# The down product of a pair moves to the front of the next round on TensorE

## The edit

TensorE's round loses the down product of its last pair, and the next round opens with it. The order of TensorE's products stays the same; the branch and the register loads now stand between gate and up of the last pair and its down product, where they stood behind that down product. The loads of a round fall from 12 to 11 registers, those ahead of the last three pairs from 8 to 5. The other engines' programs are as they were.

```diff
-                def pairs(at, count, turn):
-
-                    e = experts_of(at, count + 4)
+                def pairs(at, count, turn, first=False):
+
+                    e = experts_of(at + 1, count + 3)
                     for v in range(count):
+                        if not first or v:
+                            down(at + (v - 1), (v - 1) % 2, e[v])
                         turn_hid(at + v, v % 2)
                         if turn is not None:
                             turn_x(v, v % XRING, turn + 16 * (v // XRING))
-                        gate_up(at + (v + 2), v % 2, e[4 + v])
-                        down(at + v, v % 2, e[2 + v])
+                        gate_up(at + (v + 2), v % 2, e[3 + v])
...
-                pairs(0, PEELED, nth(4))
+                pairs(0, PEELED, nth(4), True)
...
                 last = NPAIR - 1
-                e = experts_of(last - 2, 8)
+                e = experts_of(last - 2, 5)
+                down(last - 3, (last - 3) % 2, e[1])
                 turn_hid(last - 2, last % 2)
                 gate_up(last, last % 2, e[4])
                 down(last - 2, last % 2, e[2])
```

## The program it belongs to

```python
x = x + 0.5 * ffn(layernorm(x))
x = x + attn(layernorm(x))
x = x + 0.5 * ffn(layernorm(x))

def ffn(flat):                      # 32 experts, 4 of them for each token, I = 128
    scores = sqrt(softplus(flat @ router_w.T))
    idx = top_k(scores + expert_bias, 4)
    p = normalised scores of the chosen experts
    out = sum over experts of p * (silu(clip(flat @ wg.T)) * clip(flat @ wu.T)) @ wd.T
    return out + the same product of one shared expert
```

## Where the time went without the edit

| what | value |
|---|---|
| median time of 3 runs | 462.4 us |
| the profiled execution | 461.38 us, span 459.6 us |
| TensorE matmul busy | 383.4 us, 83% |
| VectorE busy | 303.2 us, 66% |
| ScalarE busy | 199.7 us, 43% |
| GpSimd busy | 185.8 us, 40% |
| down product, line 552 | 252 matmuls, 75.4 us |
| transpose of hid, line 547 | 126 matmuls, 35.2 us, 9.2 us idle before it, released by "issue" |
| mean granted TensorE clock | 0.919 |

### Its profile

One profiled execution on the slowest core, in us unless ns is written; L12 is line 12 of the kernel. 1 busy time (PEld: TensorE's weight loads), 2 busy tenths in 40 slices (PEclk: granted clock), 3 DMA queues, 4 the chain that ended last, 5 costly groups with the idle time before them and its releaser, 6 DMA issues.

```text
span 459.6 us, 7847 instructions
## 1 busy us (share of the span) xinstructions
PE 383.4 (83%) x2244; PEld 300.2 (65%) x2245; DVE 303.2 (66%) x825; ACT 199.7 (43%) x586; POOL 185.8 (40%) x202
## 2 busy tenths in 40 slices
PE   6995999999999708887999999867899999999900
PEld 6685787887877507353568657736688887777700
DVE  5489466677777659977116506588566767777737
ACT  1305366665545215446523433224366665455321
POOL 4027655523666527451002000125755531666625
PEclk9897699999999958989899999987699999999965
DMA  7973386550222272000000100010222210222284
GB/s 251 404 284 119 88 287 212 165 177 34 82 85 86 81 272 93 1 1 0 0 0 1 46 0 1 1 47 0 81 83 74 82 50 13 88 83 81 92 324 145
DMA packets 19418, 46.14 MB, mean 100 GB/s; under 512 B 3648, under 2 KB 7872, under 8 KB 19392
## 3 DMA queue, kind: packets, MB, share of 16 engines
q1 hardware_dynamic: 13248, 29.03, 18.0%
q0 software_dynamic: 6144, 16.79, 11.2%
HBM read 34.27 MB, written 11.53 MB: 100 GB/s over the span
## 4 chain that ended last, share of the span: by engine, by line
PE 66%; DVE 16%; DMA 5%; issue 5%; POOL 5%; ACT 2%; SPq 0%; DVEq 0%; POOLq 0%; ACTq 0%
PE bank L538 25%; PE bank L552 12%; PE bank L653 6%; PE bank L660 5%; DVE x_tok L1173 4%; PE bank L632 4%; PE bank L547 4%; PE bank L522 3%; DMA arena<-y_rows 3%; POOL arena L372 3%; PE bank L434 3%; DVE arena L996 2%; DMA arena<-n_rows,x_row 1%; DVE arena L1197 1%; PE bank L455 1%
## 5 line engine op out<-in xcount | busy, mean ns | idle before, releaser
L538 PE MATMUL bank<-w_gu,arena 128*128 x504 | 133.6, 389 | 0.2 <-ACT arena L784 0.2
L538 PEld LDWEIGHTS bank<-w_gu,arena 128*128 128x128 f32 x504 | 87.6, 194 | 11.7 <-ACT arena L784 1.0
L389 POOL DMA_INDIRECT y_rows<-arena,y_row x64 | 62.3, 973 | 62.5 <-DVE arena L1131 59.7
L381 POOL DMA_INDIRECT arena<-n_rows,x_row x64 | 62.1, 971 | 45.1 <-PE bank L522 38.5
L1111 DVE TENSOR_SCALAR arena<-bank 128x256 f32<-128x256 f32 x126 | 53.5, 425 | 38.8 <-PE bank L538 36.7
L1131 DVE SCALAR_TENSOR_TENSOR arena<-arena,again,bank 128x256 f32 x126 | 60.5, 480 | 25.4 <-PE bank L552 24.1
L552 PE MATMUL bank<-w_d,arena 128*128 x252 | 75.4, 381 | 0.7 <-ACT arena L788 0.7
L792 ACT ACTIVATE arena<-arena 128x128 f32<-128x128 f32 x126 | 39.0, 310 | 75.4 <-DVE arena L1111 75.2
L434 PE MATMUL bank<-upper,ones 128*128 128x128 bf16 x506 | 38.1, 246 | 20.0 <-DVE var_eps L1191 15.0
L362 POOL TENSOR_TENSOR rstd<-var_eps,neg_half 128x4 f32<-128x4 f32 (+1 forms) x11 | 11.6, 1060 | 104.1 <-DVE var_eps L964 92.2
L552 PEld LDWEIGHTS bank<-w_d,arena 128*128 128x128 f32 x252 | 47.5, 190 | 8.5 <-ACT arena L788 2.2
(11 more groups left out here) (154 smaller groups left out, 481.9 us busy)
## 6 DMA issues: line engine op xcount, KB each, us to landing
w_gu<-in_wgu SPq DMA_DIRECT2D x16, 512.0 KB, 6.5
arena<-y_rows SPq DMA_DIRECT2D x16, 512.0 KB, 5.5
w_d<-in_wd SPq DMA_DIRECT2D x16, 256.0 KB, 7.4
n_rows<-n_tok SPq DMA_DIRECT2D x4, 512.0 KB, 5.9
w_sq<-in_wsq SPq DMA_DIRECT2D x5, 256.0 KB, 2.7
x_tok<-in_x SPq DMA_DIRECT2D x2, 512.0 KB, 4.1
arena<-n_rows,x_row POOLq DMA_INDIRECT x64, 2.8
w_key<-in_wkey SPq DMA_DIRECT2D x2, 512.0 KB, 3.7
```

Of the source, the lines that this page charges most:

```text
L381: nc.gpsimd.indirect_dma_start(out=xs[:, s % XRING, :], out_offset=None, in_=n_dram, in_offset=bass.IndirectOffsetOnAxis(ap=x_row[:, s:s + ...
L389: nc.gpsimd.indirect_dma_start(out=y_dram, out_offset=bass.IndirectOffsetOnAxis(ap=y_row[:, s:s + 1], axis=0), in_=y_all[:, s, :], in_offs ...
L538: mm = pe.matmul(bank[2 + u][:, 0:2 * I], xsT[:, u, k, :], w_gu[:, bass.ds(e, 1), k, :], start=(k == 0), stop=(k == KD - 1))
```

## Timing with the edit

The kernel now needs 7.1% more time.

The changed kernel takes 494.81 us, the median of 4 runs (494.01 to 495.9), against 462.17 us before: a ratio of 1.071, with a 95% interval of 1.068 to 1.0741. The profiled execution took 495.9 us, with a span of 494.2 us, 34.6 us more than the 459.6 us before.

The account below looks back on a forecast made before the run. TensorE bounds the loop. Plain rounds win nothing; 0.3 us for six edges of rounds turning x and 0.2 us twice before the last pairs make 2 us in all: 460.5 us, range 457 to 464.5.

Parts of the forecast that it names:

- With one load fewer (I estimate 0.1 us) and a little issue time the down product starts near 126.9: At a plain round's edge: loads begin behind gate and up, so the down product starts near 126.9 instead of 126.48.
- where I had 1.66 us: At a plain edge of the changed kernel: time from hid ready at 125.24 to the down product at 126.9.
- The rival that I named: TensorE's shallow queue starts loads late: down product 0.9 us late, 0.4 us more at sixteen edges, 468 us; slower: 0.23.
- My slower side: The whole kernel getting slower, chance 0.23; its strongest way was TensorE's shallow queue, 468 us.
- the order of the products is unchanged: In TensorE's loop: the order of the products stays, only where the loads start moves.
- TensorE's own loss about halves: At a round's edge: TensorE's own loss falls from 0.98 to about 0.4 us.
- VectorE's edge eats that: Plain rounds: VectorE's edge follows the add delayed by the down product, about 1.2 us, near today's loss; no win.
- a gain of 0.3 us at each of the six edges: Rounds that also turn x: longer pairs hide both edges better, 0.3 us for six edges.
- The other small gain: Ahead of the last pairs: the shorter load saves 0.2 us, twice.
- the mechanism that I counted on: At round edges: TensorE's loads start behind gate and up instead of after the last down product; 2 us in all.

## Afterwards

### Why the prediction was wrong

The forecast was 460.5 us, with a range of 457 to 464.5 us; the kernel takes 494.81 us, on the other side and far outside.

**The step that failed: "With one load fewer (I estimate 0.1 us) and a little issue time the down product starts near 126.9".** I read the move from 12 registers at `at` to 11 at `at + 1` as one register less, worth 0.1 us, a figure for which I had no row. It was another kind of load. The 11 registers begin four bytes behind a multiple of 16 bytes, and a load of them takes 2.64 us where one of 12 took 0.86 us before. Every edge of the loops pays for that: from hid, the gating product, to the down product made from it, it took 4.01 us where I had 1.66 us. This is the main cause, and it is shown from three sides. With the changed program's order and the old load of 12 the kernel took 462.88 us. With the old order and the new load of 11 it took 505.96 us. With the changed program and the table moved so that the same 11 numbers start on a multiple of 16 bytes it took 467.96 us.

The lengths of the loads follow a simple account. From a shifted start each further register costs 0.22 to 0.24 us: 10, 11 and 12 registers took 2.41, 2.65 and 2.87 us. From a multiple of 16 bytes four registers together cost about as much as one: 8 (ahead of the first four pairs) took 0.60 us and 12 took 0.86 us, 0.26 us for the third group. A left-over register costs as much as a group (the 13th: 0.25 us), so that 11 registers, two groups and three left over, took 1.32 us, more than 12. At a plain edge the changed kernel's load took 3.04 us and the load of 12 at the same place of the program 0.85 us, 2.19 us less, and TensorE's idle time was 2.60 - 0.40 = 2.20 us less. That the load takes four at a time is read from these lengths; what in the engine makes it so is not shown. The kernel before could not have shown it, as all of TensorE's loads in it start on a multiple of 16 bytes.

The Trainium skill, "Runtime: NRT & Kernel Launch", section on instruction fetch mechanics, gives about 200 ns per register for TENSOR_LOAD, even in bulk, where it speaks of loads that the runtime adds; here the instruction is the kernel's own and reads a table in on-chip memory. The runs from a shifted start come near that figure (0.22 to 0.24 us a register). For 12 registers from a multiple of 16 bytes an estimate by that figure would be 2.4 us, and there the measurement decides: that load took 0.86 us.

**The second part of the loss, not in the forecast at all: the clock.** Of what the span gained, 23.0 us are idle time and 12.1 us are the same matmuls taking longer. With the old load of 12 in the new place matmuls were busy for 384.8 us, so 395.5 - 384.8 = 10.7 us of the 12.1 us came with the long gaps. After a gap of 2.6 us the second gate and up took 1.90 us instead of 1.03 us, and two of the plain rounds (those that do not also transpose x) of the first mixture block ran at a mean granted clock of 0.90 and 0.89, where such rounds had 1.00 before the change. The granted clock has two levels, 1.2 and 2.4 GHz, so 0.90 is a mixture: a stretch of each of these rounds ran at the lower one. The kernel before, with gaps of at most 0.9 us, stayed at the upper one throughout these rounds. Not every long gap cost clock: the stretch behind the next gap of 2.60 us had 1.00, and so had two of the three rounds that turn x, with gaps of 1.71 and 1.94 us ahead of them. Which gap does is not settled here. The Trainium skill, "TensorE: Matmul & The Clock Gate", section "What's actually happening", says that the array's full clock is released by activity and lost in idleness; the two rounds at 0.89 and 0.90 agree.

**The rival that I named did not act.** I feared a shallow queue, in which the loads begin only when gate and up have nearly run out, with a down product 0.9 us late and 468 us. With the old load of 12 in the new place the load began at 125.7, while gate and up ran from 125.31 to 126.34, and TensorE's idle time before the down product was 0.40 to 0.50 us. My slower side had the right sign with a wrong mechanism, and its 468 us was far too small.

**What held, seen with the old load of 12 in the new place: the order of the products is unchanged, TensorE's own loss about halves, and VectorE's edge eats that.** I had forecast that TensorE's loss at a plain edge would fall from 0.98 to about 0.4 us, and that the late down product would put VectorE's edge (its own register loads at a round's front) behind TensorE's rather than beside it, so that an edge costs 1.2 us and plain rounds win nothing. TensorE's idle time was 0.40 us instead of 0.82 us; in the forecast's measure, the delay of the product, it was 126.74 - (124.77 + 1.41) = 0.56 us. The add waited 0.86 us instead of 0.20 us, VectorE's clip came 1.28 us behind its gating product, and TensorE stood for another 0.51 us two down products later. The plain round took 12.73 us, against 12.36 us before. Eight pairs 1.41 us apart take 11.28 us, so the edge cost 1.45 us against 1.08 us: plain rounds did not just win nothing, they lost 0.37 us.

**What was too hopeful:** a gain of 0.3 us at each of the six edges of the rounds that also turn x. Such a round took 13.82 us, against 13.78 us before. The other small gain, 0.2 us for the shorter load ahead of the last pairs, is there, though hardly by the count: with 5 registers it took 0.61 us and with 8 before 0.78 us, but 8 took 0.60 us ahead of the first pairs. So even the mechanism that I counted on, free of the slow load, gives 462.88 us and a ratio of 1.0024 (0.9999 to 1.0049): no gain.

### What to carry to other kernels

When an engine loads a table's entries into registers at a loop's front, start the load on a multiple of 16 bytes and take a multiple of four: here 12 registers from such a start were 2.2 us an edge cheaper than 11 from the entry behind it. A smaller count is no evidence of a cheaper load, and the load's own row in the trace shows its price; if the code needs entries from one further, move the table instead of the start. And where two engines have a loop edge of their own in the same chain of waits, look at whether the edges lie side by side or one behind the other before moving one of them: here halving TensorE's put VectorE's behind it and won nothing.

### What the runs showed that was not expected

- The start of a register load decides its price. 12 registers from a multiple of 16 bytes took 0.86 us and left 0.82 us of idle time at an edge; 12 from 4 bytes further took 2.87 us and left 3.21 us; 10 from 8 bytes further took 2.41 us and left 2.66 us.
- The new place of the edge does hide slow loads better: with the same 11 shifted registers the old order took 505.96 us and the new one 494.81 us. The place helped where the load was long, and brought nothing where it was short.
- Gaps of a loop can cost more than their own length. In the changed kernel 23.0 us of added idle time, most of it at 14 loop edges, came with 12.1 us of longer matmuls.
